# A tuned Perceiver block: down weights handled in pairs, small tables made on the chip, the load order changed

### What is the reference?

```python
x = x + xattn(layernorm(x), mask, ctx)      # one head of 1024, 1920 cached keys and values
                                            # of ctx and 128 of x, softmax
x = x + attn(layernorm(x))                  # 16 heads of 64, rotary, decay r[h]**(i-j) for i >= j,
                                            # rms norm, output projection
x = x + ffn(layernorm(x))                   # bit_linear(rms(silu(bit_linear(h, Wg)) * bit_linear(h, Wu)), Wd)

def weight_quant(w):                        # of each feed-forward matrix
    s = 1.0 / clip(mean(abs(w)), 1e-5)      # of the whole matrix
    return clip(round(w * s), -1, 1) / s
```

### What was edited?

Down units 0 to 13 lie in adjacent rooms by twos and are rounded and clamped by one instruction of 4096 columns for two units. The last down unit is loaded in two halves, and its second half is summed half by ScalarE and half by VectorE. Identity and swap matrices are compared out of an iota. The decay tile is made by 16 exponentials on ScalarE from a 128x64 tile of distances. Rotary tables, biases, rms weights and distances come in one load of 128x344. Ternary gate and up units lie eight to two adjacent rooms, not four to one. Load order, the places of the feed-forward loads in it, the places of sums and roundings, and their split between the engines are other ones.

```diff
-LOADS = [0, 1, 12, 6, 13, 2, 3, 4, 14, 8, 5, 7, 15, 11, 20, 23, 10, 9, 22, 18, 21, 17, 28, 19, 31, 16, 30, 29, 25, 37, 24, 36, 32, 26, 27, 38, 33, 39, 34, 40, 35, 44, 49, 42, 43, 41, 48, 50, 45, 46, 47, 53, 51, 52, 54, 57, 62, 55, 56, 59, 66, 58, 65, 60, 63, 61, 68, 64, 67, 69, 70]
+LOADS = [14, 0, 13, 12, 10, 5, 6, 2, 1, 3, 4, 15, 16, 11, 7, 22, 20, 9, 8, 28, 21, 23, 19, 18, 30, 17, 34, 29, 31, 24, 26, 25, 43, 38, 36, 39, 35, 27, 37, 46, 33, 32, 40, 47, 44, 41, 42, 45, 52, 49, 48, 50, 51, 54, 53, 55, 57, 56, 58, 66, 61, 67, 62, 59, 63, 60, 64, 68, 65, 70, 69]
 
 R, RL, RX = 11, 8, 4
 
@@ -77,26 +77,27 @@
 GATE, UP, DOWN = 0, NG, 2 * NG
 NF = 3 * NG
 
-FREED = [n for n in range(NG) if n % 4]
+FREED = [n for n in range(NG) if n % 8 >= 2]
+PAIRED = DOWN + 14
 UP_ROOMS = [8 * n for n in FREED] + [204, 212, 160, 168]
 DOWN_ROOMS = [UP_ROOMS[n] for n in FREED] + [128, 136, 144, 152]
 
-GATE_BEFORE = [1, 4, 10, 15, 18, 19, 22, 22, 25, 26, 26, 27, 28, 28, 29, 29]
-UP_BEFORE = [38, 38, 38, 38, 38, 40, 40, 41, 42, 42, 45, 45, 45, 47, 47, 49]
-DOWN_BEFORE = [65, 66, 71, 71, 71, 71, 71, 71, 71, 71, 71, 71, 71, 71, 71, 71]
-
-ACT_SUMS = {'scores0': 5, 'exp0': 6, 'keys00': 7, 'keys03': 8, 'scores1': 12, 'keys10': 13, 'keys13': 17, 'exp2': 18, 'keys23': 22, 'own': 31, 'lkT': 32, 'residual': 37, 'tokens': 38, 'gated0': 40, 'squared2': 43, 'gated3': 44, 'hidden': 46}
-ACT_ROUNDS = {'keys13': 6, 'scores2': 9, 'keys20': 13, 'keys22': 16, 'own': 17, 'lkT': 21, 'lqT': 29, 'vtok': 30, 'output': 31, 'residual': 32, 'gated2': 33, 'squared2': 35}
-DVE_SUMS = {'scores0': 2, 'pt0': 3, 'keys03': 4, 'merged0': 6, 'keys10': 7, 'keys13': 8, 'keys20': 12, 'tokens': 16, 'krot': 27, 'qrot': 28, 'asb': 30, 'vtok': 33, 'hidden0': 35, 'hidden2': 41, 'hidden3': 43, 'hqb': 47, 'hqT': 48}
-DVE_TERNS = {'max2': 6, 'pt2': 8, 'keys20': 10, 'keys22': 11, 'keys23': 12, 'scores3': 15, 'pt3': 16, 'krot': 18, 'qrot': 21, 'asb': 26, 'oT': 30, 'products': 31, 'hidden0': 32, 'hqT': 34}
-MEAN_SUM = {'merged1': 0, 'tokens': 1, 'hqT': 2}
+GATE_BEFORE = [16, 19, 19, 19, 19, 21, 23, 26, 27, 27, 27, 28, 28, 29, 29, 30]
+UP_BEFORE = [38, 38, 39, 39, 39, 42, 43, 43, 43, 43, 43, 45, 45, 46, 48, 48]
+DOWN_BEFORE = [66, 69, 70, 71, 71, 71, 71, 71, 71, 71, 71, 71, 71, 71, 71, 71]
+
+ACT_SUMS = {'keys02': 1, 'exp1': 2, 'keys12': 4, 'keys13': 15, 'scores2': 16, 'exp2': 17, 'keys21': 18, 'keys23': 25, 'own': 29, 'lkT': 31, 'lqT': 32, 'vtok': 33, 'ssq': 37, 'squared0': 40, 'gated1': 41, 'gated3': 42, 'hidden': 44}
+ACT_ROUNDS = {'exp1': 1, 'keys11': 2, 'scores2': 7, 'keys20': 12, 'keys22': 14, 'scores3': 16, 'exp3': 17, 'own': 22, 'lkT': 27, 'lqT': 28, 'residual': 30, 'gated1': 32, 'squared1': 35, 'gated2': 36}
+DVE_SUMS = {'max0': 1, 'keys00': 5, 'keys01': 6, 'keys03': 7, 'merged0': 8, 'scores1': 9, 'keys10': 10, 'keys11': 11, 'keys13': 13, 'merged1': 14, 'keys20': 17, 'max3': 18, 'tokens': 19, 'qrot': 21, 'oT': 22, 'products': 38, 'hidden1': 40, 'hidden2': 41, 'hqb': 44, 'hqT': 45}
+DVE_TERNS = {'max2': 5, 'pt2': 6, 'keys20': 7, 'keys22': 9, 'keys23': 11, 'merged2': 14, 'scores3': 15, 'max3': 16, 'tokens': 17, 'krot': 20, 'qrot': 24, 'asb': 28, 'oT': 30, 'products': 31, 'hidden0': 32, 'hqT': 35}
+MEAN_SUM = {'max2': 0, 'tokens': 1, 'hqb': 2}
 MEAN_TAKE = {'max2': 0, 'tokens': 1, 'hqT': 2}
-MEAN_MATMUL = {'weights20': 0, 'q2': 1, 'thq': 2}
+MEAN_MATMUL = {'weights20': 0, 'k7': 1, 'thq': 2}
 MEAN_BANK = (6, 3, 0)
 MEAN_BLOCK = min(int(point[-2]) for point in MEAN_MATMUL if MEAN_MATMUL[point] == 0)
 
-ROUNDED_ON_DVE = ((2, 4, 5, 6, 8, 11, 14, 15), (2, 4, 9, 12), (0, 1, 2, 3, 6, 7, 10))
-SUMMED_ON_DVE = ((0, 1, 4, 6, 7, 11, 12, 14), (0, 1, 2, 5, 6, 7, 12, 13, 14, 15), (0, 1, 8, 9, 14))
+ROUNDED_ON_DVE = ((0, 1, 3, 7, 8, 11, 12, 13, 14), (0, 4, 8, 10, 12, 13, 14, 15), (0, 2, 7, 8, 13, 14))
+SUMMED_ON_DVE = ((0, 1, 5, 6, 8, 9, 10, 11, 12, 13), (0, 1, 3, 5, 8, 11, 13, 14, 15), (5, 6, 10, 13, 14))
...
+def width(r):
+
+    if not DOWN <= r < PAIRED:
+        return 1
+    return 2 if r % 2 == 0 else 0
+
+
+def slopes():
+    start = 2.0 ** (-2.0 ** (-(math.log2(NH) - 3)))
+    return [start * start ** i for i in range(NH)]
+
+
+SLOPES = slopes()
+FAR = 1e9
+
+
 def rounds_on_act(r):
     return r % NG not in ROUNDED_ON_DVE[r // NG]
 
 
 def sums_on_act(f):
-    return f % NG not in SUMMED_ON_DVE[f // NG]
-
-
-def build(nc, x_in, mask, ctx, wx, bqk, bv, wl, wf, lnw_in, rmsw, rot_in, decay, ident_in, swap_in, out):
+    return f == NF - 1 or f % NG not in SUMMED_ON_DVE[f // NG]
...
-        raw = [at(f"ffn_raw{f}", f_room(f), [P, 2048], F32) for f in range(NF)]
-        w16 = [at(f"w16_{f}", f_room(f), [P, 2, 2048], I16)[:, :, 0:1024] for f in range(NF)]
-        tern = [at(f"tern{f}", f_room(f - f % 4) + (2, 6, 0, 4)[f % 4], [P, 2, 1024], FP8) for f in range(DOWN)]
-        tern += [at(f"tern{f}", f_room(f), [P, 2, 2048], BF16)[:, :, 0:1024] for f in range(DOWN, NF)]
+        raw2 = {f: at(f"ffn_pair{f}", f_room(f), [P, 4096], F32) for f in range(DOWN, PAIRED, 2)}
+        w16_2 = {f: at(f"w16_pair{f}", f_room(f), [P, 4, 2048], I16)[:, :, 0:1024] for f in range(DOWN, PAIRED, 2)}
+        tern2 = {f: at(f"tern_pair{f}", f_room(f), [P, 4, 2048], BF16)[:, :, 0:1024] for f in range(DOWN, PAIRED, 2)}
+
+        def f_tiles(name, of, shape, dt):
+
+            return {f: at(f"{name}{f}", f_room(f), shape, dt) for f in of}
+
+        alone = [*range(DOWN), *range(PAIRED, NF)]
+        raw = {f: tile[:] for f, tile in f_tiles("ffn_raw", alone, [P, 2048], F32).items()}
+        w16 = {f: tile[:, :, 0:1024] for f, tile in f_tiles("w16_", alone, [P, 2, 2048], I16).items()}
+        tern = {f: at(f"tern{f}", f_room(f - f % 8 + f % 8 // 4) + (2, 6, 0, 4)[f % 4], [P, 2, 1024], FP8)[:] for f in range(DOWN)}
+        tern |= {f: tile[:, :, 0:1024] for f, tile in f_tiles("tern", range(PAIRED, NF), [P, 2, 2048], BF16).items()}
+        for f in range(DOWN, PAIRED):
+            half = f % 2
+            raw[f] = raw2[f - half][:, 2048 * half:2048 * half + 2048]
+            tern[f] = tern2[f - half][:, 2 * half:2 * half + 2, :]
...
         def acts_upto(r):
-            return sum(rounds_on_act(n) for n in range(r + 1))
+            return sum(rounds_on_act(n) for n in range(r + 1) if width(n))
+
+        def raw_of(r):
+            return (raw2[r][:] if width(r) == 2 else raw[r]).rearrange("p (h c) -> p h c", c=1024)
+
+        def w16_of(r):
+            return (w16_2 if width(r) == 2 else w16)[r]
...
-                    sp.dma_start(raw[n][:], wf[n]).then_inc(ffn_landed[n % NG], 16)
+                    if n < NF - 1:
+                        sp.dma_start(raw[n], wf[n]).then_inc(ffn_landed[n % NG], 16)
+                    else:
+
+                        sp.dma_start(raw[n][:, 0:1024], wf[n][:, 0:1024]).then_inc(ffn_landed[n % NG], 16)
+                        sp.dma_start(raw[n][:, 1024:2048], wf[n][:, 1024:2048]).then_inc(tail_landed, 16)
...
+            nc.gpsimd.iota(swap[:], [[-1, P]], base=0, channel_multiplier=1,
+                           allow_small_or_imprecise_dtypes=True).then_inc(offsets_made, 1)
...
-                        nc.scalar.activation(junk[:], raw[f][:], ACT.Abs, accum_out=absacc[:, f:f + 1],
+                        if f < NF - 1:
+                            nc.scalar.activation(junk[:], raw[f], ACT.Abs, accum_out=absacc[:, f:f + 1],
+                                                 saturate=False).then_inc(abs_act, 1)
+                            continue
+
+                        nc.scalar.activation(junk[:, 0:1024], raw[f][:, 0:1024], ACT.Abs, accum_out=absacc[:, f:f + 1],
+                                             saturate=False).then_inc(abs_act, 1)
+                        act.wait_ge(tail_landed, 16)
+                        done["sums"] += 1
+                        junk_free(abs_act, done["sums"])
+                        nc.scalar.activation(junk[:, 0:512], raw[f][:, 1024:1536], ACT.Abs, accum_out=absacc[:, NF:NF + 1],
                                              saturate=False).then_inc(abs_act, 1)
...
-                    if not rounds_on_act(r):
+                    if not width(r) or not rounds_on_act(r):
                         continue
                     m = r // NG
 
                     act.wait_ge(scales, m + 1)
-                    nc.scalar.activation(w16[r], raw[r][:].rearrange("p (h c) -> p h c", h=2), ACT.Copy, scale=wscale[:, m:m + 1]).then_inc(round_act, 1)
+                    nc.scalar.activation(w16_of(r), raw_of(r), ACT.Copy, scale=wscale[:, m:m + 1]).then_inc(round_act, 1)
                 done["round"] = max(done["round"], upto)
...
-            act.dma_start(ident[:], ident_in).then_inc(ident_landed, 16)
             act.dma_start(bvrow[:], bv.unsqueeze(0)).then_inc(bv_landed, 16)
-            act.dma_start(bias[:], bqk).then_inc(bias_landed, 16)
             take_keys(0, 6)
+            act.dma_start(tables[:], tables_in).then_inc(tables_landed, 16)
...
-            act.dma_start(asb[:], decay).then_inc(decay_landed, 16)
```

(116 more changed lines are left out.)

4 lines of the change are left out of this document (removed).

### What does the profiler show before the change?

One profiled execution on the slowest core, in us unless ns is written; L12 is line 12 of the kernel. 1 busy time (PEld: TensorE's weight loads), 2 busy tenths in 40 slices (PEclk: granted clock), 3 DMA queues, 4 the chain that ended last, 5 costly groups with the idle time before them and its releaser, 6 DMA issues.

```text
span 314.2 us, 2374 instructions; the slowest of 8 cores (307.6 to 314.2 us)
## 1 busy us (share of the span) xinstructions
PE 236.2 (75%) x844; PEld 110.3 (35%) x844; DVE 188.0 (60%) x224; ACT 136.7 (44%) x143; POOL 7.1 (2%) x16
## 2 busy tenths in 40 slices
PE   0049999999889959367998839496999789803484
PEld 0035454465336424124443313132544224302021
DVE  3001043124306772997928799537996954976995
ACT  1010036311262325845310370025795487777991
POOL 2000000000000000000000100000000210000000
PEclk9999887889889976979889998979999958955559
DMA  7999999589999995899999999999999999793001
GB/s 207 306 340 337 350 343 323 149 257 298 342 334 335 358 344 186 243 315 335 337 346 345 354 332 348 313 269 309 344 330 345 333 353 354 266 336 159 0 0 35
DMA packets 18622, 90.39 MB, mean 288 GB/s; under 512 B 2345, under 2 KB 2729, under 8 KB 12466
## 3 DMA queue, kind: packets, MB, share of 16 engines
q1 hardware_dynamic: 17504, 88.74, 84.5%
q10 hardware_dynamic: 1106, 1.49, 1.5%
HBM read 89.96 MB, written 0.26 MB: 287 GB/s over the span
## 4 chain that ended last, share of the span: by engine, by line
PE 38%; DMA 34%; DVE 17%; ACT 4%; issue 3%; SPq 2%; DVEq 0%
PE ps L884 17%; DMA ring<-wx 11%; DMA ffn_raw<-wf 10%; DMA ring<-wl 9%; DVE tern L613 7%; DMA ring<-ctx 5%; PE ps L929 5%; DVE w L609 5%; PE ps L904 3%; PE ps L947 3%; ACT w L430 2%; PE ps L1155 2%; SPq L371 2%; PE ps L968 1%; ACT junk L419 1%
## 5 line engine op out<-in xcount | busy, mean ns | idle before, releaser
L884 PE MATMUL ps<-ring,xT 128*128 128x512 f32 x152 | 79.6, 679 | 15.2 <-DMA ring<-wl 10.7
L430 ACT ACTIVATE w<-ffn_raw,wscale 128x2048 int16<-128x2048 f32 x29 | 55.9, 1992 | 29.1 <-DVE wscale L596 29.1
L419 ACT ACTIVATE junk<-ffn_raw 128x2048 fp8e4<-128x2048 f32 x25 | 47.8, 1910 | 30.3 <-DMA ffn_raw<-wf 28.8
L579 DVE TENSOR_REDUCE absacc<-ffn_raw 128x1 f32<-128x2048 f32 x23 | 51.4, 2276 | 2.6 <-DMA ffn_raw<-wf 2.6
L613 DVE TENSOR_SCALAR tern<-w 128x2048 fp8e4<-128x2048 int16 (+1 forms) x48 | 48.9, 1046 | 6.2 <-ACT w L430 4.9
L884 PEld LDWEIGHTS ps<-ring,xT 128*128 128x128 f32 x152 | 31.6, 215 | 56.6 <-issue 40.2
L904 PE MATMUL ps<-ident,ring 128*128 128x128 f32 x120 | 18.4, 305 | 22.5 <-DMA ring<-ctx 19.9
L447 ACT COPY keysT<-ps 128x512 f32<-128x512 f32 x15 | 8.8, 585 | 54.5 <-PE ps L904 54.5
L652 DVE COPY keysT<-ps 128x512 f32<-128x512 f32 x15 | 10.4, 691 | 36.8 <-PE ps L904 36.8
L929 PE MATMUL ps<-keysT,qT 128*128 128x512 f32 x64 | 32.0, 658 | 0.0
L947 PE MATMUL ps<-ring,pT 128*128 128x512 f32 x48 | 25.5, 658 | 4.3 <-DVE pT L690 4.3
(11 more groups left out here) (152 smaller groups left out, 171.8 us busy)
## 6 DMA issues: line engine op xcount, KB each, us to landing
ffn_raw<-wf SPq DMA_DIRECT2D x48, 1024.0 KB, 14.3
ring<-wl SPq DMA_DIRECT2D x32, 512.0 KB, 9.3
ring<-wx SPq DMA_DIRECT2D x24, 512.0 KB, 14.5
ring<-ctx SPq DMA_DIRECT2D x15, 512.0 KB, 12.9
x<-x_in SPq DMA_DIRECT2D x1, 512.0 KB, 3.9
sc<-mask SPq DMA_DIRECT2D x1, 512.0 KB, 10.5
sc<-mask ACTq DMA_DIRECT2D x1, 512.0 KB, 9.6
asb<-decay ACTq DMA_DIRECT2D x1, 512.0 KB, 8.5
```

Of the source, the lines that this page charges most:

```text
L419: nc.scalar.activation(junk[:], raw[f][:], ACT.Abs, accum_out=absacc[:, f:f + 1], saturate=False).then_inc(abs_act, 1)
L430: nc.scalar.activation(w16[r], raw[r][:].rearrange("p (h c) -> p h c", h=2), ACT.Copy, scale=wscale[:, m:m + 1]).then_inc(round_act, 1)
L579: nc.vector.tensor_reduce(absacc[:, f:f + 1], raw[f][:], AX.X, ALU.add, apply_absolute_value=True).then_inc(abs_dve, 1)
L884: ins = nc.tensor.matmul(ps[:, b + h, :], lhs[:, c, :], ring[SLOT[units[c]]][:, 512 * h:512 * h + 512], start=(c == 0), stop=(stop and c = ...
```

### What were the times without the change?

| what | before |
|---|---|
| time, median of 3 runs | 313.63 us (313.55 to 315.97) |
| the profiled execution's own time | 316.07 us |
| its span, slowest core (core 4); all cores | 314.2 us; 307.6 to 314.2 us |
| DMA bytes read | 89.96 MB, 287 GB/s over the span |
| rounding a unit, ScalarE (L430) | x29, 1992 ns |
| rounding a unit, VectorE (L609) | x19, 1280 ns |
| clamping a unit, VectorE (L613) | x48, 1046 ns |
| sum of a unit, ScalarE (L419), VectorE (L579) | x25, 1910 ns; x23, 2276 ns |
| load of decay; of identity; of swap | 512 KB; 64 KB; 64 KB |

### Faster or slower?

New time over old: 0.9857, so faster.

| | before | changed |
|---|---|---|
| median of 20 runs each, side by side | 316.38 us (313.55 to 325.92) | 311.92 us (308.57 to 318.15) |
| ratio, 95% interval | | 0.9857 (0.9821 to 0.9892) |
| the profiled execution's own time | 316.07 us | 310.16 us |
| span of its slowest core; all cores | 314.2 us; 307.6 to 314.2 us | 308.3 us; 301.1 to 308.3 us |
| DMA bytes read | 89.96 MB | 89.34 MB |

The kernel became 1.4% faster, 4.5 us. The twenty runs of before lie higher than the first three did (316.4 against 313.6 us).

The account below looks back on a forecast made before the run. Bounds: the nearly unbroken load queue, then a VectorE and ScalarE tail on the down weights. Bytes 1.8 + order 1 + split last load 1.3 + pairs 1.2 = 5.3 us off 313.6, so 308.3 us; range 304.5 to 313.5 us.

Parts of the forecast that it names:

- The tail: VectorE and ScalarE work on the down weights after the last load: 1.3 us saved in the last sum, 1.2 in roundings and clamps.
- Bytes: Load queue, DMA share 0.99 between 130 and 200 us: 608 KB fewer loaded save 1.8 us at 335 GB/s.
- Order: Load queue: gate loads start after sixteen others instead of one, left for the lag at 55 to 65 us; 1 us counted.
- the first lag: Loads from 55 to 65 us at 135 GB/s, TensorE busy throughout and holding the ring; filling it worth up to 6 us.
- Split last load: Last down unit's sum, 1.91 us after landing: halves, the second split between two engines, leave near 0.6 us; 1.3 saved.
- Pairs: Down-weight roundings and clamps: ten VectorE instructions fewer at about 0.16 us fixed cost are 1.6 us, 1.2 kept.
- Exponentials on ScalarE are free: The sixteen exponentials for the decay fall where ScalarE is idle two thirds of the time; no cost counted.
- Later gates could widen the second lag: Rival: later gate weights delay their mean and up-load rooms, lag 5 us wider, 314 to 317 us; over 1% slower 0.11.
- the second lag: Loads from 115 to 130 us at 230 GB/s, waiting for the gate weights to be made ternary.

### Why was the prediction right, and where its sizes were off?

The measured outcome, 4.5 us off 316.4 (ratio 0.9857), has no single cause. Its largest part lies ahead of the last landing, which came 4.0 us earlier in one trace of the changed kernel and 2.5 in another. One cause is that fewer loads are made: with the decay, identity and swap loads put back alone, the kernel gave up 2.2 us of its gain (0.5 to 3.9); with these loads removed from the kernel before, its small tables merged into one load and the new rooms taken over, it gained 2.5 us (ratio 0.9922, 1.5 to 3.5 us). The other is the order: with the old order and places put back alone, 2.0 us were lost (0.2 to 3.8). The tail gave the remainder: 0.86 us from pairs, and 0.6 or 0.1 us in the mean over the cores from the split last load, nothing of it on the longest cores. The parts add up to more than 4.5 us; their intervals cover that.

- *Bytes: 608 KB are 1.8 us at 335 GB/s.* The size is right: measured 2.2 and 2.5 us, and 1.8 lies in the intervals of both. The reading behind it was a queue at 0.99 busy for 70 us. That the bytes did it, and not also an earlier start, isn't shown: with fewer loads alone the first matmul came at 14.9 instead of 15.7 us too.
- *Order: gates put later are left for the first lag, worth up to 6 us, 1 counted.* That the place of the gates can make this lag is shown, within the new order: in the changed kernel the stretch from 45 to 70 us ran at 338 GB/s in the mean of all cores, and with nothing but the old gate places it fell to 278, with 8 us lost (4 to 11). The 1 us lies in the interval of the 2.0 measured for the whole order, so the size stays open. The 6 us were too many even as a bound, since they were read on core 4, whose lag was the deepest: 135 GB/s from 55 to 65 us, where the mean of the eight cores was 231. By this mean the lag is worth 10 us x (335 - 231) / 335 = 3.1 us. Nor did the order fill it alone: the stretch from 45 to 70 us went from 286 to 338 GB/s, but with the old order put back it stayed at 315. So of its (338 - 286) x 25 us = 1.3 MB, or 3.9 us of queue, less than half is the order's by these traces, one of each kernel. Part was given back: 314 instead of 341 GB/s from 13 to 30 us, 328 instead of 338 from 135 to 200 us. What the forecast missed was the way: not so much that gates fill the lag as that the context and query weights, no longer behind gates, land earlier. With the old gate places alone the first matmul moved from 13.3 to 16.0 us (15.7 in the kernel before), and on core 3 TensorE worked 8.0 instead of 14.1 us between 13 and 30 us, and then 24.8 of the 25 us from 45 to 70, where it held the ring.
- *Split last load: 1.3 us saved.* This term failed on the cores that count. Where VectorE was idle at the landing, on four cores, sum to scale took 1.82 to 1.84 us instead of 3.08: 1.25 saved. But on the two longest cores it took 3.53 and 3.04 us. On core 3 VectorE began its 512 columns 1.21 us after ScalarE had begun its own, because it was still in a row of three sums of 2.2 us each, units 10, 13 and 14, and these 1.21 us are the whole of 3.04 less 1.83. In a second trace of the changed kernel six cores took 2.88 to 3.53 us. The forecast asked how long the last sum takes and not whether both engines are free when it can begin. That three of VectorE's sums come so late is the likely reason: with the old places and split of the sums, where units 10 and 13 are ScalarE's, all eight cores took 1.79 to 1.84 us; but the order was old there too, so this was argued and not isolated.
- *Pairs: ten VectorE instructions fewer at 0.16 us, 1.2 kept.* Mis-sized: 0.86 us, 20.15 to 19.29 us from scale to end on nearly every core. For clamps the constant is too large: six in a row took 3.71 us, 0.62 each, two pair clamps 2.36 us, 1.18 each, so 0.06 us saved per clamp. The 0.16 came from a row of four pieces of 512 columns, 1.11 us, that holds a pause: the first two started 0.21 us apart (0.50 us for two of 0.29 each) and the third 0.61 us after the first. With 0.21 instead of 0.28 the same working gives (4 x 0.21 - 0.62) / 3 = 0.07 us. Only a rounding with its dependent clamp gives more (unit to unit 1.93 us before, pair to pair 3.60 us: 0.26 saved). Three such pairs and four other clamps make 1.0 us, of which 0.86 arrived.
- *Exponentials on ScalarE are free.* Right as far as a trace shows: on core 3 they took 2.4 us from 182.6 us on, in a stretch of 70 us that left ScalarE 42 us idle, and VectorE used the decay tile only at 219.7 us, when the products came. ScalarE's sums of up units stood right behind them, but it then waited 8.1 us for the scale, which seven sums in a row on VectorE held up.
- *Later gates could widen the second lag, 314 to 317 us.* Didn't happen: the gate scale came at 113.0 us instead of 117.1, and from 115 to 130 us the loads ran at 276 GB/s in the mean of all cores, 265 before.

Rows behind the last bullets. Before, core 4: the four pieces as two rows, then scale, rounding, clamp, next rounding, and the end.

```profile
284.54 0.50 DVE L851 TENSOR_SCALAR hqb<-hq 128x512 bf16<-128x512 int16 x2 [1.39 <-ACT hq L555]
285.15 0.49 DVE L851 TENSOR_SCALAR hqb<-hq 128x512 bf16<-128x512 int16 x2
...
290.14 0.16 DVE L596 RECIPROCAL wscale<-wmean 128x1 f32<-128x1 f32 x1
290.34 1.29 DVE L609 TENSOR_SCALAR w<-ffn_raw,wscale 128x2048 int16<-128x2048 f32 x1
291.66 0.69 DVE L613 TENSOR_SCALAR tern<-w 128x2048 bf16<-128x2048 int16 x1
292.27 1.28 DVE L609 TENSOR_SCALAR w<-ffn_raw,wscale 128x2048 int16<-128x2048 f32 x1
...
310.30 0.75 DVE L861 SCALAR_TENSOR_TENSOR xd<-ps,scalars,xd 128x512 f32<-128x512 f32 x1 [0.72 <-PE ps L1189]
```

Changed, core 3: the same landmarks, and the exponentials with what stood beside and behind them.

```profile
284.88 0.16 DVE L651 RECIPROCAL scalars<-scalars 128x1 f32<-128x1 f32 x1
285.08 2.35 DVE L666 TENSOR_SCALAR w_pair<-ffn_pair,scalars 128x4096 int16<-128x4096 f32 x1
287.54 1.23 DVE L671 TENSOR_SCALAR tern_pair<-w_pair 128x4096 bf16<-128x4096 int16 x1
288.68 2.35 DVE L666 TENSOR_SCALAR w_pair<-ffn_pair,scalars 128x4096 int16<-128x4096 f32 x1
...
292.58 2.36 DVE L671 TENSOR_SCALAR tern_pair<-w_pair 128x4096 bf16<-128x4096 int16 x2
...
304.17 0.75 DVE L921 SCALAR_TENSOR_TENSOR xd<-ps,scalars,xd 128x512 f32<-128x512 f32 x1 [0.72 <-PE ps L1249]
```

```profile
182.59 2.44 ACT L555 ACTIVATE asb<-tables 128x64 f32<-128x64 f32 x16
...
182.68 15.43 DVE L628 TENSOR_REDUCE scalars<-ffn_raw 128x1 f32<-128x2048 f32 x7
...
199.26 7.68 ACT L482 ACTIVATE w<-ffn_raw,scalars 128x2048 int16<-128x2048 f32 x4 [8.13 <-DVE scalars L651]
```

The sum forecast 5.3 us; 4.5 came (5.0 when the changed kernel was run again beside other runs of before). That it came so close is in part luck: the tail was put too high (2.5 us, where 1.0 to 1.5 came in the mean of the cores), and fewer loads and order were rather put too low (2.8 us, where putting them back one at a time cost 4.2, with wide intervals). The time named, 308.3 us, lies 3.6 us under the measured 311.9. 2.8 us of this come from where the sum was taken off: the median of three runs, 313.6 us, where twenty gave 316.4. The range of 304.5 to 313.5 us held.

On fixed cost per instruction, the Trainium skill ("VectorE: DVE Perf Modes", section "The TRN2 errata — SBUF-src ops pay a fixed extra latency per instruction") says that a single large tile pays it once and many small tiles each time. The traces agree in kind, and show the size for clamps that follow each other: two merged into one saved 0.06 us.

The Trainium skill ("DMA: Bandwidth & Descriptors", section "Specifications") gives about 358 GB/s as the limit of HBM for one core. On core 3 of the changed kernel the 25 us from 45 to 70 us, at a DMA share of 0.99, agree with it at 342 GB/s, but single stretches go above it: a slice of 7.7 us shortly before the last landing ran at 377 GB/s. As an estimate, at 342 GB/s the 89.34 MB take 261 us, 18 us less than the 279 us to the last landing; that is what start and lags still cost.

### What carries over to other kernels?

In a kernel that fills one load queue for most of its span, count bytes first: 608 KB of constants that the chip can make were worth about 2 us, as much as the whole new order, each known to within 1.8 us. Where loads go ahead of the ones that the first matmul needs, the cost is paid twice, once as a later start and once, tens of us later, when the engine that started late holds the buffers that the queue wants. When a last piece is split so that two engines share it, check on the slowest core, not on the typical one, that both are idle at that moment. When a cost per instruction is worked out from a merged row, look first whether the row holds a pause.

### What did the hardware show that was not expected?

The same kernel, profiled twice, ended at a mean of 300.8 us with a mean granted TensorE clock of 0.890 and at 302.9 us with 0.843. Over the cores of its 20 runs, a core whose clock was 0.01 lower took 0.9 us longer (a straight line through 160 spans and clocks, which scatter by 2.8 us around it). This is as large as the terms under study, so a difference of 1 or 2 us between landmarks of single traces at different clocks proves nothing by itself.

Sixteen exponentials of 128x64 took 0.25 us each by themselves, but started within 2.2 us, one in 0.15 us: the last 0.10 us of each was overlapped by the next one.
